# Another order for the passage from layer 0 to layer 1, and adapters loaded in eight transfers

**Profiler page.** How to read it: one execution, slowest core, us unless ns; L and a number is a source line. 1 busy time by engine, 2 the same in 40 slices (tenths; PEclk the granted TensorE clock), 3 DMA queues, 4 the chain that set the end, 5 groups by cost and what they waited for, 6 DMA issues and landing times.

```text
span 1800.9 us, 26055 instructions
## 1 busy us (share of the span) xinstructions
PE 1716.5 (95%) x9192; PEld 1440.6 (80%) x9192; DVE 829.9 (46%) x2316; ACT 643.5 (36%) x1214; POOL 58.0 (3%) x98
## 2 busy tenths in 40 slices
PE   5789999978999999999899999999999999999999
PEld 4768888867888888887688888888878888888887
DVE  5146555654333333345643444344365667654111
ACT  2346556533332232332623232323224556640000
POOL 2000000010000000001000000000002000000000
PEclk9689999978999999999899999999999999999999
DMA  6656776539333332323522222222214464535552
GB/s 127 141 115 154 166 162 167 142 91 115 87 82 73 84 85 73 86 74 78 134 58 79 63 73 58 79 64 72 59 60 102 128 171 134 171 101 209 173 182 91
DMA packets 232907, 196.35 MB, mean 109 GB/s; under 512 B 176888, under 2 KB 188376, under 8 KB 232574
## 3 DMA queue, kind: packets, MB, share of 16 engines
q1 hardware_dynamic: 227998, 190.00, 40.5%
q0 software_dynamic: 2768, 2.13, 0.9%
q10 hardware_dynamic: 2064, 3.17, 0.6%
HBM read 115.55 MB, written 50.33 MB: 92 GB/s over the span
## 4 chain that ended last, share of the span: by engine, by line
PE 72%; DVE 3%; ACT 1%; DMA 1%; issue 0%; SPq 0%; DVEq 0%
PE ps L1033 66%; PE ps L1167 2%; PE ps L1119 1%; PE ps L2056 1%; DVE w_lo L1518 1%; DMA filt<-filt 1%; PE ps L2272 0%; PE ps L1624 0%; PE ps L1110 0%; PE ps L1932 0%; ACT tail_hi L1709 0%; DVE tail_lo L1699 0%; DVE xp_lo L787 0%; DVE x_lo L781 0%; DVE tail_lo L1518 0%
## 5 line engine op out<-in xcount | busy, mean ns | idle before, releaser
L1033 PE MATMUL ps<-xp_hi,filt 128*128 128x512 f32 x1024 | 330.4, 404 | 4.9 <-DMA filt<-filt 3.2
L1033 PE MATMUL ps<-w_hi,y_hi 128*128 128x512 f32 x576 | 231.7, 402 | 0.0
L1033 PE MATMUL ps<-w_hi,y_lo 128*128 128x512 f32 x576 | 228.7, 397 | 0.0
L1033 PE MATMUL ps<-w_lo,y_hi 128*128 128x512 f32 x576 | 228.5, 397 | 0.0
L1033 PEld LDWEIGHTS ps<-xp_hi,filt 128*128 128x128 f32 x1024 | 187.6, 191 | 46.1 <-issue 4.1
L1033 PE MATMUL ps<-xp_lo,filt 128*128 128x512 f32 x512 | 203.0, 397 | 0.0
L787 DVE SCALAR_TENSOR_TENSOR xp_lo<-ps,mods_pair,xp_hi 128x512 fp32r<-128x512 f32 x128 | 96.3, 752 | 181.3 <-ACT xp_hi L444 179.7
L444 ACT ACTIVATE xp_hi<-ps,mods_pair 128x512 fp32r<-128x512 f32 x128 | 88.4, 691 | 243.0 <-PE ps L1033 242.8
L460 ACT ACTIVATE y_nat<-ps,mods_pair 128x512 f32<-128x512 f32 x128 | 99.5, 778 | 211.0 <-PE ps L1033 211.0
L1033 PEld LDWEIGHTS ps<-w_lo,y_hi 128*128 128x128 f32 x576 | 108.9, 189 | 26.2
L1033 PEld LDWEIGHTS ps<-w_hi,y_hi 128*128 128x128 f32 x576 | 109.0, 189 | 23.6
(11 more groups left out here) (344 smaller groups left out, 3155.3 us busy)
## 6 DMA issues: line engine op xcount, KB each, us to landing
x_in<-x_state SPq DMA_DIRECT2D x96, 256.0 KB, 3.9
filt<-filt SPq DMA_DIRECT2D x128, 128.0 KB, 2.7
x_res<-x_state SPq DMA_DIRECT2D x32, 512.0 KB, 3.9
x_state<-x_res SPq DMA_DIRECT2D x32, 512.0 KB, 2.9
filt<-filt SPq DMA_DIRECT2D x128, 96.0 KB, 2.4
ring<-y_dram SPq DMA_DIRECT2D x22, 512.0 KB, 5.3
raw<-in_x SPq DMA_DIRECT2D x16, 512.0 KB, 5.4
x_res<-in_x SPq DMA_DIRECT2D x16, 512.0 KB, 5.0
```

Of the source, the lines that this page charges most:

```text
L1033: ins = nc.tensor.matmul(out, st[x0], mv[x1], start=first and t == 0, stop=last and t == 2, **kw)
```

**Timings so far.**

| | us |
|---|---|
| median of 3 runs | 1804.03 |
| lowest and highest | 1802.96 and 1810.96 |
| the profiled execution, its own time | 1802.71 |
| its span | 1800.9 |
| TensorE busy (matmul) | 1716.5 (95%) |
| VectorE busy | 829.9 (46%) |
| ScalarE busy | 643.5 (36%) |

**Computes.**

```python
def _layer(x, style, w, b, mw, mb, typ):          # same, upsample, same, downsample
    s = style @ mw.T + mb
    weight = SCALE * w * s[:, None, :, None]
    demod = lax.rsqrt(jnp.sum(weight * weight, axis=(2, 3)) + EPS)
    weight = weight * demod[:, :, None, None]
    ...
# layer 0: 8 low-rank experts of rank 16, routed by a softmax over x @ Wr + br
# layer 1:
base_out = jnp.matmul(x, kernel) + bias
A_eff = jnp.einsum('bn,nri->bri', gate, lora_A)
B_eff = jnp.einsum('bn,nor->bor', gate, lora_B)
Ax = jnp.einsum('bri,bti->btr', A_eff, x_flat)
delta_flat = jnp.einsum('bor,btr->bto', B_eff, Ax)
Ax_s = jnp.einsum('ri,bti->btr', lora_A_shared, x_flat)
delta_flat = delta_flat + jnp.einsum('or,btr->bto', lora_B_shared, Ax_s)
...
x = x + _L0_ffn_ref(_L0_cond_ref(x, cond_512, ...), ...)
x = x + _L1_ffn_ref(_L1_cond_ref(x, cond_512, ...), ...)
```

**Change tried.** The passage from layer 0 to 1 gets functions of its own on ScalarE and VectorE, and new orders on TensorE and on the issuing engine. The modulations that need no square root become a part of their own, ahead of the others; setting the pads becomes the last part. The shared adapter of layer 1 is split from before the convolutions of pair 0 on, in another layout of the writes. The adapters come in eight transfers instead of two, and `ffn_B` of layer 0 in one instead of eight, with a copy that regroups it. The diff, cut:

```diff
 def sp_drain(sp, l):                      # layer 0
     load_residual(sp, l, i, 0)
+    if l == 0:
+        load_residual(sp, l, i, 1)
+        sp_load_x(sp, 1, 0)
+        store_x(sp, l, i, 0)
+        sp_load_x(sp, 1, 1)
+        store_x(sp, l, i, 1)
...
+def act_drain_0(act):
+    l, m, n = 0, 1, PAIRS - 2
+    act_split_y(act, l, n)
+    act_prep_modw(act, m)
+    for q in range(2):
+        act_y(act, l, n + 1, q, 1)
+    act_route(act, l, n)
+    act_split_y(act, l, n + 1)
+    act_root(act, m)
+    act_tail_in(act, l, n)
+    act_prep_conv(act, m)
+    act_filter_in(act, m, 0, 0)
+    act_route(act, l, n + 1)
+    act_split_x(act, m, 0, 0)
+    act_tail_in(act, l, n + 1)
+    act_halves(act, m, 0, 0)
+    act_filter_in(act, m, 1, 1)
+    act_first(act, m, 0, 0, 0)
+    act_filter(act, m, 0, 0)
+    act_first(act, m, 0, 1, 0)
+    act_split_x(act, m, 1, 1)
...
 def act_fill(act, m):
     act_halves(act, m, 1, 1)
     act.wait_ge(s["pe_o"], pid(m, 0))
+    if m == 1:
+        act_shared_a(act)
+        act_shared_b(act, 0)
     act_narrow(act, m, 0)
     act_y(act, m, 0, 0, 0)
+    if m == 1:
+        act_shared_b(act, 1)
     act_narrow(act, m, 1)
     act_y(act, m, 0, 1, 0)
     act_filter(act, m, 1, 1)
-    if m == 1:
-        act_shared(act)
...
-DVE_PREP = (dve_prep_sq, dve_prep_forms, dve_prep_blurred, dve_prep_s, dve_prep_var, dve_prep_mods,
-            dve_prep_lower, dve_prep_bias, dve_prep_bias_out)
+DVE_PREP = (dve_prep_sq, dve_prep_forms, dve_prep_blurred, dve_prep_s, dve_prep_var, dve_prep_mods_s, dve_prep_mods,
+            dve_prep_lower, dve_prep_bias, dve_prep_bias_out, dve_prep_pads)
...
+def dve_drain_0(dve):
+    l, m, i, n, g = 0, 1, GROUPS - 1, PAIRS - 2, EDGE_SETS - 1
+    dve_prep_sq(dve, m)
+    dve_prep_forms(dve, m)
+    dve_y(dve, l, g, n + 1, 0, 1)
+    dve_prep_blurred(dve, m)
+    dve_y(dve, l, g, n + 1, 1, 1)
+    dve_prep_s(dve, m)
+    dve_route(dve, l, n)
+    dve_prep_var(dve, m)
+    dve_prep_mods_s(dve, m)
+    dve_prep_mods(dve, m)
+    dve_tail_in(dve, l, n)
+    dve_prep_lower(dve, m)
+    dve_prep_pads(dve, m)
+    dve_mods_pair(dve, m, 0, 0)
+    dve_edge(dve, m, 0, 0)
+    dve_filter_in(dve, m, 0, 0)
+    dve_route(dve, l, n + 1, 7)
+    dve_prep_bias(dve, m)
+    dve_edge(dve, m, 0, 1)
+    dve_add(dve, l, i, 0)
+    dve_tail_in(dve, l, n + 1)
+    dve_prep_bias_out(dve, m)
+    nc.vector.tensor_copy(mods_pair[:, 0, CB], mods[:, CB, 0:2])
+    dve_split_x(dve, m, 0, 0)
+    dve_halves(dve, m, 0, 0)
+    dve_edge(dve, m, 0, 2)
+    dve_mods_pair(dve, m, 1, 1)
+    dve_filter_in(dve, m, 1, 1)
+    dve_first(dve, m, 0, 0, 0)
+    dve_add(dve, l, i, 1)
+    dve_filter(dve, m, 0, 0)
...
 def pe_drain_0(pe):
     pe_project(pe, l, i, 0)
     pe_conv(pe, l, n + 1, 1)
     pe_prep_s(pe, m)
+    pe_transpose_y(pe, l, n + 1, False)
+    pe_prep_norms(pe, m)
     pe_project_T(pe, l, i, 0)
-    pe_prep_norms(pe, m)
+
+    pe.wait_ge(s["act_f"], whole_y(n + 1, 1))
+    pe_prep_conv(pe, m)
+    pe_project(pe, l, i, 1, 7)
     pe_tail(pe, l, i, 0)
-    pe_transpose_y(pe, l, n + 1, False)
-
-    pe.wait_ge(s["act_f"], whole_y(n + 1, 1))
+    pe_prep_bias(pe, m, 0)
+    pe.wait_ge(s["mods_ready"], m + 1)
+    pe_edge(pe, m, 0, 1)
+    pe_project_T(pe, l, i, 1)
+    pe_prep_bias(pe, m, 1)
+
+    pe.wait_ge(s["dve_e"], edge_count(m, 0, 4))
+    pe_halves(pe, m, 0)
+    pe.wait_ge(s["forms_out"], m + 1)
+    pe_first(pe, m, 0, 0)
+    pe_edge(pe, m, 0, 2)
     pe.wait_ge(s["dve_o"], pid(l, n + 1) + 1)
-    pe_project(pe, l, i, 1)
-    pe_prep_conv(pe, m)
-    pe_project_T(pe, l, i, 1)
-    pe_prep_bias(pe, m, 0)
     pe_tail(pe, l, i, 1)
-    pe_prep_bias(pe, m, 1)
-    pe_enter(pe, m, lambda: None)
+
+    pe.wait_ge(s["dve_e"], edge_count(m, 0, 6))
+    pe_filter(pe, m, 0)
+    pe_edge(pe, m, 0, 3)
+    pe_first(pe, m, 0, 1)
+    pe_edge(pe, m, 0, 4)
...
 def pe_fill(pe, m):
     pe_halves(pe, m, 1)
+    if m == 1:
+        pe_shared(pe)
     pe_narrow(pe, m, 0)
     pe_conv(pe, m, 0, 0)
...
     if m == 1:
-        pe_shared(pe)
+        pe.wait_ge(s["shared_ready"], 1)
+        pe.wait_ge(s["kernel_dve"], 2 * GROUPS + 1)
...
 def ffn_load(act, l):
-    for ob in range(8):
-        small(nat_0[:, ob].rearrange("p (h r) -> p h r", h=8),
-              w(0, "ffn_B")[:, P * ob:P * ob + P, :].rearrange("h o r -> o h r"))
+    small(nat_0[:], w(0, "ffn_B").rearrange("h (p s) r -> p h (s r)", s=8))
...
+def regroup_0(dve):
+    dve.wait_ge(s["small_loaded"], small_count(0))
+    nc.vector.tensor_copy(nat_s[:].rearrange("p s (h r) -> p s h r", h=8),
+                          nat_0[:].rearrange("p h (s r) -> p s h r", s=8)).then_inc(s["nat_ready"], 1)
...
 def load_adapters(sp):
-    sp.dma_start(mix_in[0][:], w(1, "ffn_lora_A").rearrange("n (c r) d -> c n (r d)", c=8)).then_inc(mix_loaded[0], 16)
-    sp.dma_start(mix_in[1][:], w(1, "ffn_lora_B").rearrange("n (c o) r -> c n (o r)", c=8)).then_inc(mix_loaded[1], 16)
+    for t in range(4):
+        sp.dma_start(mix_in[0][:, L * t:L * t + L], w(1, "ffn_lora_A").rearrange("n (c r) d -> r c n d", c=8)[t]) \
+            .then_inc(mix_loaded[t], 16)
+    rows_b = w(1, "ffn_lora_B").rearrange("n (c t o) r -> t c n (o r)", c=8, t=4)
+    for t in range(4):
+        sp.dma_start(mix_in[1][:, L * t:L * t + L], rows_b[t]).then_inc(mix_loaded[4 + t], 16)
```

More of the change, by code:

```diff
@@ L92, in build @@
             nat_0 = sb("nat_0", [P, 8, P], stack=area)
+            nat_s = sb("nat_s", [P, 8, P], stack=area)
             mix_in = [sb(f"mix_in_{m}", [P, 4 * L], stack=area) for m in "ab"]
@@ L236, in build @@
             small_loaded narrow_pe wide_pe raw_act raw_dve shared_ready bias_row kernel_loaded kernel_act kernel_dve
-            gate_loaded gate_ready mix_pe mix_act mix_stored mixed_loaded mixed_act mixed_dve base_act base_dve
+            gate_loaded gate_ready mix_pe mix_act mix_stored mixed_loaded mixed_act mixed_dve base_act base_dve nat_ready
             cleared sq_forms modw_T modw_out forms_hi
@@ L248, in build @@
         raw_loaded = [sem(f"raw_loaded{t}") for t in range(4)]
-        mix_loaded = [sem(f"mix_loaded_{m}") for m in "ab"]
+        mix_loaded = [sem(f"mix_loaded{t}") for t in range(8)]
         ring_loaded = [sem(f"ring_loaded{t}") for t in range(4)]
@@ L393, in sp_drain @@
             load_residual(sp, l, i, 0)
+            if l == 0:
[4 more added lines that the diff above has]
+                store_x(sp, l, i, 1)
+                sp_shift_filter(sp, 1, 0)
+                sp_load_x(sp, 1, 2)
+                sp_shift_filter(sp, 1, 1)
+                return
             store_x(sp, l, i, 0)
@@ L521, in act_step @@
                 split_adapter_act(act, i + 1)
+        def act_drain_0(act):
[19 more added lines that the diff above has]
+            act_split_x(act, m, 1, 1)
         def act_drain(act, l):
+            if l == 0:
+                act_drain_0(act)
+                return
             m, n = l + 1, PAIRS - 2
@@ L535, in act_drain @@
                 act_route(act, l, n)
-            if l == 0:
-                act_tail_in(act, l, n)
             act_root(act, m)
-            if l > 0:
-                act_prep_conv(act, m)
-                act_tail_in(act, l, n)
+            act_prep_conv(act, m)
+            act_tail_in(act, l, n)
             act_split_y(act, l, n + 1)
[L543 to L546, removed]
             act_filter_in(act, m, 0, 0)
@@ L553, in act_drain @@
             act_first(act, m, 0, 1, 0)
-            if l > 0:
-                act_tail_in(act, l, n + 1)
+            act_tail_in(act, l, n + 1)
             act_filter(act, m, 0, 0)
@@ L704, in dve_prep_var, with dve_prep_mods_s @@
                             ALU.mult, ALU.add).then_inc(s["var_ready"], 1)
+        def dve_prep_mods_s(dve, l):
+            v = nc.vector
+            v.tensor_copy(mods[:, S0], s_all[:, 0])
+            v.tensor_scalar(mods[:, BT3], s_all[:, 3], bias_col[:, 2:3], None, ALU.mult)
+            link(dve, v.tensor_scalar(mods[:, BT2], s_all[:, 2], bias_col[:, 1:2], 2.0, ALU.mult, ALU.mult))
+            v.tensor_copy(bias_v[:, 1], mods[:, BT2]).then_inc(s["bias_in"], 1)
+            link(dve, v.tensor_copy(up_bias[:], mods[:, BT2].unsqueeze(2).to_broadcast([P, B, 12])))
+            v.tensor_scalar(up_bias[0:C, :, 0:1], up_bias[0:C, :, 0:1], 7.0 / 8.0, None, ALU.mult)
+            link(dve, v.tensor_scalar(up_bias[C:P, :, 11:12], up_bias[C:P, :, 11:12], 7.0 / 8.0, None, ALU.mult))
         def dve_prep_mods(dve, l):
@@ L715, in dve_prep_mods @@
             link(dve, v.tensor_tensor(d_all[:], d_all[:], newton[:], ALU.mult))
-            v.tensor_copy(mods[:, S0], s_all[:, 0])
             for m, x0, x1 in ((G1, d_all[:, 0], d_all[:, 1]), (G2, s_all[:, 1], s_all[:, 2]), (G3, d_all[:, 2], s_all[:, 3])):
@@ L721, in dve_prep_mods @@
             v.tensor_scalar(mods[:, BT1], d_all[:, 1], bias_col[:, 0:1], None, ALU.mult)
[L722 to L727, removed]
```

(98 more changed lines are left out.)

**After the run.** New time over old: 0.9847, so faster.

| | before | after |
|---|---|---|
| median, us (first comparison) | 1803.49 (4 runs) | 1777.38 (4 runs) |
| lowest and highest | 1801.93, 1810.96 | 1774.22, 1782.84 |
| ratio, 95% interval | | 0.9847, 0.9823 to 0.987 |
| median, us, second comparison (last experiment) | 1805.10 (11 runs) | 1784.97 (6 runs) |
| ratio, 95% interval | | 0.9888, 0.9866 to 0.991 |

A forecast was written before the change was run, and what follows sets the result against it. TensorE was taken to bound the kernel, busy 95% of the span, losing time where layers meet. Passage 8 us, shared adapter 5 and prologue 2 to 3 made 15.5 us: 1804 to 1788.5 us, range 1779 to 1799.

The forecast's parts named there:

- the three places: Passage from layer 0 to 1 (8 us), shared adapter of layer 1 (5 us), prologue (2 to 3 us).
- of about 10 us idle 6 come back: Passage from layer 0 to 1: forms and modulations first, edges and convolutions interleaved, return 6 of TensorE's 10 us idle.
- 2 to 3 us of clock: Passage, 370 to 390 us: denser work returns 2 to 3 us of 15.1 us of matmuls at about half clock.
- the parts of mix_in_b take away 1.70 us: Prologue: four parts replace one 2 MB transfer that makes TensorE wait 1.70 us; within the prologue's 2 to 3 us.
- ffn_B's fewer packets help a little: Prologue: ffn_B comes in far fewer packets, its regrouping copy hidden; no size of its own within 2 to 3 us.
- ScalarE's mixing copies bound the rest: Prologue: ScalarE's mixing copies go on bounding the rest, so the gain there is only 2 to 3 us.
- 5 us, less a little for y_nat standing behind the splits: Layer 1's shared adapter: splits run under the convolutions, removing TensorE's 4.38 us wait; 5 us with the clock.
- layers 1, 2 and 3 otherwise keep their order: Layers 1, 2 and 3: passages change only by where the modulations stand; no gain or loss counted.
- a rival: Interleaved order stalls TensorE, low clock moves, eight transfers delay second pair's input; ends near 1806 us; no separate chance given.

The follow-up runs named there:

- last experiment: The changed kernel itself, run again beside the one with the old prologue loads: 1784.97 us (6 runs), ratio 0.9888 to the kernel before.

**Why the prediction was wrong.**

The direction and the three places were right; the sum was too small (15.5 us forecast, 26 measured) and the range ended 1.6 us too high. In the second comparison the change took off 20 us, which would have lain inside the range. The number was also near by luck: a loss of 7.8 us that nobody had foreseen stands against gains that were larger than forecast, and 5.5 us of the difference between the two traces lie where the code is the same.

**The main cause of the outcome is the passage from layer 0 to 1, and it was mis-sized.** The step was: of about 10 us idle 6 come back, and 2 to 3 us of clock, together 8 us. With the old order put back alone the kernel took 1797.05 us, 16.3 us more than a kernel with the new order on the same chip (the changed kernel with ffn_B in eight transfers, 1780.74 us); in the traces the passage and the fill (the stretch from the passage to the first transposes of layer 1) took 15.2 us more than in the changed kernel. In the traces of before and after TensorE's idle time in the passage fell from 12.6 us (49.54 less 36.95 busy) to 2.8 (36.04 less 33.24), so 9.8 us came back, not 6; its busy time fell by 3.7 us at a mean granted clock of 0.91 in place of 0.79. Together 13.5 us. The low clock also reached past the passage: with the old order the fill behind it, unchanged in code, took 16.4 us in place of 14.0. Both terms were too small: the waits of the trace before added up to over 12 us, not to about 10, and of them nearly all came back, not six tenths. The largest (4.21 us for z_sb, 3.15 for gu_lo, 1.5 for e_x, 1.2 for mid_lo) were waits for VectorE results; after the change 0.5 us for z_sb was left of them, and only 1.8 us for x_lo was new.

**The prologue's bound was named wrongly.** The step was that the parts of mix_in_b take away 1.70 us, ffn_B's fewer packets help a little, and ScalarE's mixing copies bound the rest: 2 to 3 us. The first transposes came 7.8 us earlier. ScalarE's longest idle time there was not between mixing copies; it was 8.91 us for the second pair's x, and the copies stood behind it. That load could not be issued before 60.96 us, since the queue was held for 50.77 us by eight loads of ffn_B. With the loads of the prologue undone alone, the wait was there again (8.75 us), the first transposes 5.0 us later and the time 9.2 us above the changed kernel on the same chip. The look had been at what TensorE waited for, which named a ScalarE result, and not at what ScalarE had waited for. Which of the two changes of loads does it is half settled: with ffn_B alone back in eight transfers the kernel took 1780.74 us, no wait for x appeared, and those eight transfers held the queue for 23.7 us in place of 50.8. In that execution, though, TensorE's matmuls ran at the slower rate up to about 52 us, in place of 40, and ScalarE came to x at 60.85 us in place of 55.38; and in one execution with all the changed loads, in which TensorE was fast from 40 us on, ScalarE still waited 3.57 us for x. So the split adapters took away the larger part of the wait, by an estimate from these rows (some 3 us of it would be left with ffn_B in eight), and what ffn_B in one transfer adds when TensorE is fast early is open. Why a queue that holds two transfers of 2 MB takes twice as long over the same later loads is open too; the rate between 20 and 40 us was 117 GB/s before, 153 with split adapters alone and 195 with both.

The Trainium skill, in DMA: Bandwidth & Descriptors, section "Issuing engines are not separate DMA queues", says that the sequencer's time to initiate a transfer "is usually small relative to the DMA itself". Here both are seen: the eight issues of ffn_B took 50.77 us and what stood behind them was late, while eight loads of another adapter took 21.5 us issued in a row and 0.43 to 1.14 us each when a step of layer 1 lay between them.

**The shared adapter was right in mechanism, and what it would collide with was missed.** The step was 5 us, less a little for y_nat standing behind the splits. The fill became 9.8 us shorter, twice that: 5.8 us less idle and 4.0 us less busy time, at granted clock 1.00 in place of 0.79. But the step "layers 1, 2 and 3 otherwise keep their order" failed: it put the cost there at nothing. Eight loads for layer 2 start right behind the filter shifts of pair 1, and the shorter fill moved the steps of layer 1 some 10 us closer to them. They held the queue for 21.5 us, the shift of pair 2's filter left late, TensorE waited 5.8 us and then ran 4.9 us at granted clock 0.50, and the first four pairs took 91.97 us in place of 84.20. With those loads spread over eight steps the same stretch took 83.67 us and the kernel 1772.05 us, 8.7 us less than the kernel with them in a row on that chip (1780.74). With the shared adapter alone put back the wait fell to 0.8 us and the time was 4.5 us above that same kernel. In the traces the two effects, 9.5 and 7.8 us, leave a net of 1.7 us. That the 4.5 us are near the 5 us forecast is luck: the gain was twice as large, the loss was not in the sum, and the four runs with the adapter put back spread over 11 us.

The prediction named a rival: TensorE stands before small edge and bias products, so low clock stretches move and do not vanish, and the eight transfers delay the second pair's input. A low clock stretch did come up in a new place, but behind the filter's shift and not behind those products; in the passage the mean granted clock rose from 0.79 to 0.91. The second pair's input was issued earlier, at 39.86 us in place of 60.96.

**What to carry to other kernels.**

Read the issuing engine's timeline beside the compute engines': a row in which one group of transfers takes 20 or 50 us to issue sets the date of everything behind it, and a stage that is made shorter brings the consumers closer to the block. Spreading such a group over later steps was worth 8.7 us here. Price a wait by asking what the waiting engine's releaser had itself waited for, and go down until a transfer or a busy engine is reached. When a new order removes a list of small waits, go through them one by one in place of taking a share; here 9.8 of 12.6 us of idle time came back. Then add the matmuls that ran at the low clock behind them.

**What the runs showed of the hardware that was not expected.**

How early TensorE's matmuls reach their full rate differs between executions of one kernel. In the first trace of the changed kernel sixteen mixing matmuls took 2.08 us from 42 us on; in the second trace of the same kernel all four groups of mix_in_a took 3.51 to 3.68 us, until 58 us. The first transposes came at 89.40 and at 97.71 us. The profile's granted clock reads 1.00 over those groups in both traces, so there the durations decide. Of the eight profiled executions of this case four had the slow start and four the fast one, the kernel before among the latter; it was not seen with a slow start, so what a slow start costs it is not known. The ratios of the change in its two comparisons, 0.9847 and 0.9888, go the same way as the starts of the two traces, but that this is their cause is not shown.

The Trainium skill, in TensorE: Matmul & The Clock Gate, section "What's actually happening", says that the number of matmuls at the low rate at a kernel's start varies from run to run. The two traces of the changed kernel agree: 3.51 against 2.13 us for the first sixteen mixing matmuls.

How long a transfer takes to issue depended on what went ahead of it: eight loads of 112 KB each took 21.5 us in a row and 0.43 to 1.14 us each when they were spread over eight steps.

ScalarE's copy of 1024 elements into tail_hi took 2.0 us in the old layout, where it is read contiguously and written alternately into two halves, and 1.13 us in the new, where it is written contiguously and read with a step of two. VectorE's subtraction into tail_lo went from 2.0 us (3.99 for two) to 1.22 us; there the form of one of the two reads changed with that of the write. On ScalarE the form of the write weighed more than that of the read.
